# Two graph-attention gather loops: GpSimd executes a drain after every five indirect transfers

## Chip, cores and metric

The kernel runs on one core of a Trainium2 chip. The metric is the device time of one launch in microseconds (us). It was measured three times: 32817.18, 32843.47 (median) and 32866.0 us.

## What is computed

Four layers of a graph network work on 12,500 nodes with 16 features each and 400,000 edges sorted by their destination; after each layer stands a residual and a layer norm. The first layer is a graph attention network (GAT) of two attention steps, and only its two gathers are touched by the change:

```python
def _gat_layer(x, src, dst, W, a_s, a_d, b, heads, outc):
    h = (x @ W).reshape(N, heads, outc)
    alpha_s = (h * a_s).sum(-1)
    alpha_d = (h * a_d).sum(-1)
    e = jax.nn.leaky_relu(alpha_s[src] + alpha_d[dst], SLOPE)
    m = jax.ops.segment_max(e, dst, num_segments=N)
    p = jnp.exp(e - m[dst])
    z = jax.ops.segment_sum(p, dst, num_segments=N)
    alpha = p / (z[dst] + 1e-16)
    out = jax.ops.segment_sum(h[src] * alpha[:, :, None], dst, num_segments=N)
    return out.reshape(N, heads * outc) + b
...
h = jax.nn.selu(_gat_layer(x, src, dst, W1, a_src1, a_dst1, b1, H1, C1))   # 3 heads
h = jax.nn.selu(_gat_layer(h, src, dst, W2, a_src2, a_dst2, b2, H2, C2))   # 1 head
```

The other three layers (a graph convolution of two steps, a sheaf layer and a tensor-product layer) have gathers and scatters of their own.

## The kernel before

The edges are laid out as 128 lanes (one per SBUF partition) of `LANE` = 3125 columns, and worked on in `NCH` = 25 chunks of `CH` = 125 columns. `over_chunks` makes a loop of 12 pairs (one chunk in buffer 0, one in buffer 1) and writes the 25th chunk behind it.

`gat_gather` is the stage that the change touches. It is called twice, with the names `g1g` (table rows of 19 values: 16 features and 3 logits) and `g2g` (33 values). In each chunk:

- **GpSimd** (POOL) runs `gather_column_loop`: it waits until the buffer `G[b]` has been stored (`freed`), copies the chunk's source indices to `stage[b]` (line 489), waits for that copy, and issues 125 indirect transfers (line 493). Each reads 128 rows of the table `tab` in HBM, one per partition, at the indices in one column of `stage[b]`, and writes one column of `G[b]`. Each adds 16 to the semaphore `got[b]` when its data has landed. Between the 125 stands no wait.
- **VectorE** (DVE) first does a side job that has nothing to do with the gather (`histograms` in `g1g`: one-hot columns for degree counts, lines 690 and 692; `count_in_group` in `g2g`: ranks of edges, lines 995 to 1004), with TensorE. Then it waits until `got[b]` has all 125 transfers and runs a running maximum over the gathered logits (line 780).
- **SyncE** (SP) waits for that scan and stores `G[b]` and the maxima to HBM (line 804), which frees the buffer.

GpSimd's instructions are issued by its sequencer, which runs ahead of the engine: it decodes transfers, puts them into the engine's queue, and itself executes waits, branches and drains. An indirect transfer's row in the profile lasts while GpSimd generates its descriptors; the data lands later.

Every `nc.Block()` of the program ends with a DRAIN on each engine and a barrier of all engines. So the kernel before executes drains on GpSimd as well, but none inside a loop of transfers: behind the last of the 125 of a stage (line 762), behind the 100 transfers of `extract` (line 418), behind those of `spread` (line 461), of the sheaf layer's scatters (line 1350), and behind single ones in `mend_tables` (line 388) and `lane_carries` (line 331).

`gather_column_loop` is also called by `gcn_gather` (names `c1c` and `c2c`, 85 transfers in a chunk) and by `sheaf_edges` (`se`, 125); these calls stay as they are.

Of the kernel before, what the change touches and what calls it, by code (L numbers as in the profile page):

```python
# [30 lines left out]
CH = 125  # L31
NCH = LANE // CH
PAIRS = NCH // 2
GRP = 5
# [56 lines left out]
def over_chunks(eng, body, chain=None, per=0):  # L91

    with eng.Fori(0, PAIRS) as j:
        if chain:
            chain.enter(j, 2 * per)
        body(2 * j, 0, j)
        body(2 * j + 1, 1, j)
        if chain:
            chain.leave(PAIRS, 2 * per)
    body(NCH - 1, 0, PAIRS)  # L100


def cols(i, n=CH):
    return bass.ds(i * n, n)


def rows(ap, lane=LANE):

    return ap[0:P * lane, :].rearrange("(p c) f -> p c f", p=P)
# [373 lines left out]
    return k.spread_buf[0:n * F].rearrange("(r f) -> r f", f=F)  # L483


def gather_column_loop(g, k, i, j, b, table, G, stage, staged, freed, credit, got, index, count=CH):

    g.wait_ge(freed[b], (j + 1) * credit)
    g.tensor_copy(stage[b][:, 0:count], index[:, bass.ds(i * CH, count)]).then_inc(staged[b], 1)
    g.wait_ge(staged[b], j + 1)  # L490
    g.nop(nofuse=True)
    for t in range(count):
        g.indirect_dma_start(out=G[b][:, t, :], out_offset=None, in_=table,  # L493
                             in_offset=bass.IndirectOffsetOnAxis(ap=stage[b][:, t:t + 1], axis=0)
                             ).then_inc(got[b], 16)
# [249 lines left out]
def gat_gather(k, name, table, F, heads, edges, maxes, carry, side):  # L745

    FX = F - heads  # L750
    with ExitStack() as st:
        c = Ctx(k.nc, st)
        G = [c.sb(f"{name}_G{b}", [P, CH, F]) for b in range(2)]
        S = [c.sb(f"{name}_S{b}", [P, CH, heads]) for b in range(2)]
        stage = [c.sb(f"{name}_stage{b}", [P, CH], I32) for b in range(2)]
        neg = c.sb(name + "_neg", [P, CH])
        side = side(k, c, name + "h")
        staged = [c.sem(f"{name}_staged{b}") for b in range(2)]
        got = [c.pool_dma_sem(f"{name}_got{b}") for b in range(2)]
        stored = [c.sem(f"{name}_stored{b}") for b in range(2)]  # L760
        scanned, step = c.sem(name + "_scanned"), c.sem(name + "_step")
        with k.nc.Block() as block:
            @block.gpsimd
            def _(g):
                over_chunks(g, lambda i, b, j: gather_column_loop(
                    g, k, i, j, b, table, G, stage, staged, stored, 32, got, k.src_i))

            @block.vector
            def _(v):
                ch = Chain(v, step)  # L770
                ch(v.memset(carry[:, 0:heads], -BIG))
                side.vector_first(v)

                def chunk(i, b, j):
                    side.vector_groups(v, ch, i)
                    v.wait_ge(stored[b], (j + 1) * 32)
                    ch(v.tensor_scalar(neg[:, :], k.keep_d[:, cols(i)], 1.0, BIG, ALU.subtract, ALU.mult))
                    v.wait_ge(got[b], (j + 1) * (16 * CH))
                    for h in range(heads):
                        ch.loose(v.tensor_tensor_scan(S[b][:, :, h], neg[:, :], G[b][:, :, FX + h],  # L780
                                                      carry[:, h:h + 1], ALU.add, ALU.max))
                    ch.wait()
                    v.tensor_copy(carry[:, 0:heads], S[b][:, CH - 1, :]).then_inc(scanned, 1)
                    v.wait_ge(scanned, i + 1)
                over_chunks(v, chunk, ch, 1 + heads + side.groups * side.steps)
                side.vector_last(v)

            @block.tensor
            def _(pe):
                side.tensor_first(pe)  # L790
                over_chunks(pe, lambda i, b, j: side.tensor_groups(pe, i))

            @block.scalar
            def _(a):
                side.scalar(a)

            @block.sync
            def _(s):
                for b in range(2):
                    s.sem_inc(stored[b], 32)  # L800

                def chunk(i, b, j):
                    s.wait_ge(scanned, i + 1)
                    s.dma_start(edges.rearrange("p (c f) -> p c f", f=F)[:, cols(i), :],
                                G[b][:, :, :]).then_inc(stored[b], 16)
                    s.dma_start(rows(maxes)[:, cols(i), :], S[b][:, :, :]).then_inc(stored[b], 16)
                over_chunks(s, chunk)
                s.wait_ge(stored[0], 32 * (PAIRS + 2))
                s.wait_ge(stored[1], 32 * (PAIRS + 1))
# [83 lines left out]
def gcn_gather(k, name, table, values, left, scans, carry, side):  # L893

    with ExitStack() as st:
# [9 lines left out]
        with k.nc.Block() as block:  # L905
            @block.gpsimd
            def _(g):
                over_chunks(g, lambda i, b, j: gather_column_loop(
                    g, k, i, j, b, table, G, stage, staged, stored, 16, got, k.src_i, PCH))
# [400 lines left out]
def sheaf_edges(k, name, table, scans, messages, first, carry, w1, b1, w2, b2, direct, wide):  # L1310
# [6 lines left out]
    with ExitStack() as st:  # L1317
# [32 lines left out]
        with k.nc.Block() as block:  # L1350
            @block.gpsimd
            def _(g):
                def gather(i, b, j):
                    gather_column_loop(g, k, i, j, b, table, G, stage, staged, free, 1, got, k.src_i)

                def scatter(i, b, j):
                    scatter_column_loop(g, k, i, j, b, messages, M, rstage, rstaged, messaged, sent)
                for b in range(2):
                    g.sem_inc(mfree[b], 1)
                gather(0, 0, 0)  # L1360
                with g.Fori(0, PAIRS) as j:
                    gather(2 * j + 1, 1, j)
                    scatter(2 * j, 0, j)
                    gather(2 * j + 2, 0, j + 1)
                    release_messages(g, 0, j, sent, mfree)
                    scatter(2 * j + 1, 1, j)
                    release_messages(g, 1, j, sent, mfree)
                scatter(NCH - 1, 0, PAIRS)
                g.wait_ge(sent[0], 16 * SC * (PAIRS + 1))
# [926 lines left out]
```

## Time and profile before

| | us |
|---|---|
| median of three runs | 32843.5 |
| the profiled execution | 32805.3 |
| its span | 32803.6 |
| stage `g1g`: first transfer's start to last one's | 217.2 to 4405.3 |
| stage `g2g`: first transfer's start to last one's | 6159.9 to 10152.6 |
| GpSimd busy in the span | 22519.2 (69%) |
| VectorE busy in the span | 16302.6 (50%) |

The profile's page lists busy time by engine and the costliest groups of instructions. A group's line gives: line of the code, engine, operation, output and inputs by name, count, busy us in all, mean ns of one, and the idle time of its engine just before, with what ended it. `<-issue` there means that the engine waited for nothing that the profile shows. The names POOLq, ACTq and so on stand for the sequencer of an engine; DRAIN and EVENT_SEMAPHORE rows are its own and don't count as busy time.

### The profile page before, as it was taken

To read this page: it belongs to the slowest core of one execution; us is meant where nothing else is said; L and a number is where in the kernel's file an instruction comes from. 1 tells how busy PE (TensorE), PEld (TensorE's weight loads), DVE (VectorE), ACT (ScalarE), POOL (GpSimd) and SP (SyncE) were. 2 spreads that over 40 slices of the span, in tenths; PEclk is the share of its full clock that TensorE was granted. 3 is DMA by queue.
4 is the path that set the end of the run, shared out by engine and by line. 5 is a ranking of instruction groups with operands and counts; after the bars stand their busy time and mean duration, and the time that the engine had idled before them with its cause. 6 is when DMAs were issued, how large, how long until landed. Compare 5 with 4: busy or idle time off the path is not lost. (4 is left out here: it accounts for less than half of the span.)

```text
span 32803.6 us, 271822 instructions
## 1 busy us (share of the span) xinstructions
PE 13671.4 (42%) x71326; PEld 10460.0 (32%) x71326; DVE 16302.6 (50%) x34865; ACT 2588.5 (8%) x3901; POOL 22519.2 (69%) x20450
## 2 busy tenths in 40 slices
PE   2111100211110277775777445353535441666663
PEld 1111100211110166664666423232323230444442
DVE  4444439344443677775777534344444443444442
ACT  0000000000000000000000001010101010333330
POOL 5777750477775288885888677777777774777772
PEclk5555555555555588886888756666666665777775
DMA  3111113111112311111111100000000002000001
GB/s 54 16 16 16 16 11 144 17 27 27 27 28 49 106 32 32 32 30 22 34 31 34 21 14 11 14 11 14 11 14 11 14 10 60 17 17 13 17 11 56
DMA packets 1088986, 932.93 MB, mean 28 GB/s; under 512 B 580668, under 2 KB 1031892, under 8 KB 1063892
## 3 DMA queue, kind: packets, MB, share of 16 engines
q1 hardware_dynamic: 440100, 695.25, 7.2%
q0 software_dynamic: 646368, 201.76, 6.4%
q10 hardware_dynamic: 1872, 28.29, 0.2%
q8 instruction: 285, 4.67, 0.1%
q14 instruction: 361, 2.96, 0.0%
HBM read 497.08 MB, written 426.83 MB: 28 GB/s over the span
## 5 line engine op out<-in xcount | busy, mean ns | idle before, releaser
L493 POOL DMA_INDIRECT se_G<-tab,se_stage x3125 | 3328.5, 1065 | 1038.4 <-issue 1018.4
L493 POOL DMA_INDIRECT g1g_G<-tab,g1g_stage x3125 | 3143.9, 1006 | 1038.8 <-issue 1019.7
L1100 POOL DMA_INDIRECT messages<-pe_M,pe_rstage x2625 | 3199.1, 1219 | 859.7 <-issue 791.5
L493 POOL DMA_INDIRECT g2g_G<-tab,g2g_stage x3125 | 2949.0, 944 | 1038.2 <-issue 1019.2
L1100 POOL DMA_INDIRECT messages<-se_M,se_rstage x2625 | 3039.7, 1158 | 873.5 <-issue 792.5
L493 POOL DMA_INDIRECT c1c_G<-tab,c1c_stage x2125 | 2789.2, 1313 | 659.0 <-issue 640.1
L493 POOL DMA_INDIRECT c2c_G<-tab16b,c2c_stage x2125 | 2737.8, 1288 | 659.0 <-issue 640.1
L1497 PE MATMUL se_pTV<-ident,se_pair 128*32 128x128 f32 x3125 | 544.1, 315 | 4199.6 <-DVE se_pair L1404 4199.3
L711 PE MATMUL g1gh_acc<-g1gh_oh_hi,g1gh_oh_lo 128*128 128x100 bf16 x6250 | 634.0, 284 | 3488.1 <-DVE g1gh_oh_hi L692 3488.1
L1011 PE MATMUL g2gh_pB<-ident_b,src_lo 128*128 128x128 bf16 x2625 | 665.1, 286 | 3253.3 <-DVE rank L1004 3208.4
L1214 PE MATMUL c2cm_acc<-c2cm_hot,c2cm_part 128*128 128x512 f32 x6500 | 1712.0, 424 | 400.5 <-DVE c2cm_hot L1205 400.5
L1214 PE MATMUL c1cm_acc<-c1cm_hot,c1cm_part 128*128 128x512 f32 x6500 | 1728.1, 427 | 347.7 <-DVE c1cm_hot L1205 347.7
L1497 PEld LDWEIGHTS se_pTV<-ident,se_pair 128*32 128x32 f32 x3125 | 285.4, 106 | 4577.6 <-issue 4527.3
L999 DVE SCALAR_TENSOR_TENSOR g2gh_junk<-g2gh_pB,g2gh_src_f,earlier 128x128 f32<-128x128 f32 (+4 forms) x2625 | 1454.1, 615 | 431.8 <-PE g2gh_pB L1013 427.2
L711 PEld LDWEIGHTS g1gh_acc<-g1gh_oh_hi,g1gh_oh_lo 128*128 128x128 bf16 x6250 | 497.9, 139 | 3624.1 <-DVE g1gh_oh_hi L692 3624.1
L1403 DVE COPY se_pair<-se_G 128x80 f32 (+1 forms) x625 | 149.7, 240 | 2916.0 <-DMA se_G<-tab,se_stage 2777.4
L1214 PEld LDWEIGHTS c2cm_acc<-c2cm_hot,c2cm_part 128*128 128x128 f32 x6500 | 1332.7, 209 | 690.8 <-issue 390.0
L1214 PEld LDWEIGHTS c1cm_acc<-c1cm_hot,c1cm_part 128*128 128x128 f32 x6500 | 1345.0, 211 | 642.3 <-issue 339.9
L1708 DVE TENSOR_TENSOR pe_outer<-pe_X,pe_A 128x640 f32 x625 | 522.0, 835 | 1968.2 <-PE pe_pT L1736 1881.8
L1011 PEld LDWEIGHTS g2gh_pB<-ident_b,src_lo 128*128 x2625 | 274.5, 105 | 3456.3 <-issue 3356.4
L1743 PE MATMUL pe_pM<-p_wm,pe_outT 128*128 128x16 f32 x6250 | 905.1, 282 | 1062.1 <-ACT pe_outT L1770 1062.1
L1205 DVE TENSOR_SCALAR c2cm_hot<-c2cm_row,c2cm_first 128x512 fp32r<-128x512 f16 x3250 | 1312.5, 482 | 39.5 <-issue 36.5
(594 smaller groups left out, 33610.3 us busy)
## 6 DMA issues: line engine op xcount, KB each, us to landing
scans<-g1w_W SPq DMA_DIRECT2D x25, 3187.5 KB, 9.9
c1cm_row<-match SPq DMA_DIRECT2D x500, 128.0 KB, 3.0
c2cm_row<-match SPq DMA_DIRECT2D x500, 128.0 KB, 3.0
edges<-g2g_G SPq DMA_DIRECT2D x25, 2062.5 KB
g2w_G<-edges SPq DMA_DIRECT2D x25, 2062.5 KB, 11.6
scans<-g2w_W SPq DMA_DIRECT2D x25, 2062.5 KB, 7.3
g1g_G<-tab,g1g_stage POOLq DMA_INDIRECT x3125, 2.4
g2g_G<-tab,g2g_stage POOLq DMA_INDIRECT x3125
```

Source lines behind the costliest of these rows:

```text
L493: g.indirect_dma_start(out=G[b][:, t, :], out_offset=None, in_=table, in_offset=bass.IndirectOffsetOnAxis(ap=stage[b][:, t:t + 1], axis=0) ...
L711: mm = pe.matmul(acc[2 if o and direct else o][:, 0:NT], oh_lo[o][:, g, :], oh_hi[o][:, g, :], start=False, stop=True, skip_group_check=True)
L999: ins = v.scalar_tensor_tensor(out=junk[g][:, :], in0=pB[:, 0:(g + 1) * P], scalar=src_f[:, g:g + 1], in1=k.earlier[:, (GRP - 1 - g) * P:] ...
L1011: pe.matmul(pB[:, g * P:(g + 1) * P], k.src_lo[:, at].to_broadcast([P, P]), k.ident_b[:, :], start=True, stop=False)
L1100: g.indirect_dma_start(out=view, in_=M[b][:, DC + t, :], in_offset=None, out_offset=bass.IndirectOffsetOnAxis(ap=stage[b][:, t:t + 1], axis=0)
L1205: v.tensor_scalar(self.hot[m % 2][:, j, :], self.row[:, 0, m * BE * P:(m + 1) * BE * P], self.first[:, j:j + 1], None, ALU.is_equal).then_ ...
L1214: mm = pe.matmul(self.acc[m % 2][:, :], self.part[part][:, j * MR:(j + 1) * MR, :].rearrange("p r f -> p (r f)"), self.hot[m % 2][:, j, :] ...
L1403: ch(v.tensor_copy(pair[:, :, 0, :], G[b][:, at, 0:D]))
L1497: mm = pe.transpose(pT[:, g * P:(g + 1) * P], pair[:, g, :, :].rearrange("p n d -> p (n d)"), k.ident[:, :])
L1708: v.tensor_tensor(outer[:, :, :, :], bc(X[b][:, at, :], [P, GRP, D, DE], 3), bc(A[b][:, at, :], [P, GRP, D, DE], 2), ALU.mult).then_inc(ou ...
L1743: mm = pe.matmul(pM[:, g * D:(g + 1) * D], outT[:, g * P:(g + 1) * P], w[:, :], start=True, stop=True)
```

## The change

`gather_column_loop` gets a parameter `pace`, false unless given. With it, GpSimd's sequencer executes a `drain` before the transfers numbered 5, 10, ... 120 of a chunk (`GRP` = 5): 24 drains among 125 transfers. `gat_gather` passes it in both of its stages. No other instruction is added, removed or put elsewhere on any engine; code below is two lines further down.

```diff
-def gather_column_loop(g, k, i, j, b, table, G, stage, staged, freed, credit, got, index, count=CH):
+def gather_column_loop(g, k, i, j, b, table, G, stage, staged, freed, credit, got, index, count=CH, pace=False):
 
     g.wait_ge(freed[b], (j + 1) * credit)
     g.tensor_copy(stage[b][:, 0:count], index[:, bass.ds(i * CH, count)]).then_inc(staged[b], 1)
     g.wait_ge(staged[b], j + 1)
     g.nop(nofuse=True)
     for t in range(count):
+        if pace and t % GRP == 0 and t:
+            g.drain()
         g.indirect_dma_start(out=G[b][:, t, :], out_offset=None, in_=table,
                              in_offset=bass.IndirectOffsetOnAxis(ap=stage[b][:, t:t + 1], axis=0)
                              ).then_inc(got[b], 16)
@@ gat_gather @@
                 over_chunks(g, lambda i, b, j: gather_column_loop(
-                    g, k, i, j, b, table, G, stage, staged, stored, 32, got, k.src_i))
+                    g, k, i, j, b, table, G, stage, staged, stored, 32, got, k.src_i, pace=True))
```

## Rows read from the trace of the kernel before

**Rows 1.** The page: busy us (share) xinstructions, and the two gathers' groups.

```profile
PE 13671.4 (42%) x71326; PEld 10460.0 (32%) x71326; DVE 16302.6 (50%) x34865; ACT 2588.5 (8%) x3901; POOL 22519.2 (69%) x20450
...
L493 POOL DMA_INDIRECT g1g_G<-tab,g1g_stage x3125 | 3143.9, 1006 | 1038.8 <-issue 1019.7
...
L493 POOL DMA_INDIRECT g2g_G<-tab,g2g_stage x3125 | 2949.0, 944 | 1038.2 <-issue 1019.2
```

**Rows 2.** Waits of VectorE: who waited for what, us in total, times, longest.

```profile
DVE g1g_S L780 <- DMA g1g_G<-tab,g1g_stage: 1631.8, 25, 65.8
DVE g2g_S L780 <- DMA g2g_G<-tab,g2g_stage: 1494.1, 25, 60.9
```

**Rows 3.** Waits of GpSimd, same columns.

```profile
POOL g1g_G L493 <- issue: 1019.7, 3100, 3.4
POOL g2g_G L493 <- issue: 1019.2, 3100, 3.3
...
POOL c1c_G L493 <- issue: 640.1, 2100, 0.3
...
POOL g2g_stage L489 <- SPq L800: 247.5, 1, 247.5
POOL g1g_stage L489 <- SPq L800: 214.8, 1, 214.8
```

**Rows 4.** The tile g1g_G: ns min/median/max of a transfer, and issue to landing.

```profile
L493 POOL DMA_INDIRECT g1g_G<-tab,g1g_stage x3125: 938/945/1582, 217.2 to 4405.3; - x196
...
DMA to landing us min/median/max: 2.2/2.4/5.2
```

**Rows 5.** Timeline of GpSimd in g1g: start us, us, engine, line, operation [idle before].

```profile
699.99 0.94 POOL L493 DMA_INDIRECT g1g_G<-tab,g1g_stage  x1 [0.30 <-issue]
704.29 0.94 POOL L493 DMA_INDIRECT g1g_G<-tab,g1g_stage  x1 [3.35 <-issue]
705.54 0.94 POOL L493 DMA_INDIRECT g1g_G<-tab,g1g_stage  x1 [0.31 <-issue]
```

**Rows 6.** Line 762, end of the gather stages: count, ns min/median/max, first and last start.

```profile
L762 POOLq DRAIN  x2: 11842/11884/11926, 4396.3 to 10143.6; - x2
```

**Rows 7.** Timeline at the end of g1g, GpSimd and VectorE.

```profile
4405.27 0.95 POOL L493 DMA_INDIRECT g1g_G<-tab,g1g_stage  x1 [0.30 <-issue]
4407.74 1.28 DVE L780 TENSOR_TENSOR_SCAN g1g_S<-g1g_neg,carry,g1g_G 128x125 f32<-128x125 f32 x3 [65.08 <-DMA g1g_G<-tab,g1g_stage]
```

**Rows 8.** Line 388, a drain behind one transfer.

```profile
L388 POOLq DRAIN  x2: 2484/2502/2519, 4563.4 to 27502.4; - x2
```

**Rows 9.** Timeline around the first drain of line 388, GpSimd and VectorE.

```profile
4563.67 0.95 POOL L391 DMA_INDIRECT g1m_row<-g1m_tab,first_dst  x1 [88.06 <-PEq L388]
4565.87 0.15 DVE L399 CAST by_dst_mend_from<-g1m_row 128x1 int32<-128x1 f32 x1 [28.78 <-DMA g1m_row<-g1m_tab,first_dst]
```

**Rows 10.** Drains that begin after a wait for the landing: 2, 101 and 105 transfers.

```profile
L331 POOLq DRAIN  x9: 212/220/222, 4581.4 to 32336.2; - x9
...
L461 POOLq DRAIN  x4: 8306/8311/8313, 4889.6 to 28030.0; - x4
...
L1350 POOLq DRAIN  x1: 8640/8640/8640, 27303.8 to 27303.8; - x1
```

**Rows 11.** A drain behind an engine instruction without any transfer (line 595).

```profile
L595 POOLq DRAIN  x2: 294/303/312, 4414.8 to 4475.4; - x2
```

**Rows 12.** Timeline of GpSimd around that drain.

```profile
4414.82 0.21 POOL L604 IOTA g1o_idx<- 128x100 int32 x1 [8.59 <-ACTq L595]
```

**Rows 13.** Timeline of GpSimd at a chunk's border in g1g.

```profile
382.81 0.94 POOL L493 DMA_INDIRECT g1g_G<-tab,g1g_stage  x1 [0.30 <-issue]
383.76 0.29 POOL L489 COPY g1g_stage<-src_i 128x125 int32 x1
384.81 0.97 POOL L493 DMA_INDIRECT g1g_G<-tab,g1g_stage  x1 [0.76 <-POOL g1g_stage L489]
```

## The prediction, made before the changed kernel was run

> **What bounds the kernel now.** I read the page first: GpSimd is the busiest engine, and each of the two gathers holds it for 3125 transfers [rows 1]. An average says nothing of these two stages, so the second view is who waits for whom there. VectorE waits 25 times, once a chunk, for the last transfer to land: 1631.8 us in g1g and 1494.1 us in g2g, that is 65.3 and 59.8 us in each chunk [rows 2]. So VectorE's side job, with TensorE behind it, is done some 60 us before the gather is. GpSimd, on the other hand, waits for a buffer only once per stage, before its first chunk [rows 3]; all its other idle time is `issue`. Both stages are a row of transfers back to back, and whatever is added between two of them adds to the stage, hence to the kernel, as each stage ends in a barrier of all engines.
>
> The third view is the row of transfers itself. One lasts 945 ns in the median [rows 4], the next starts 0.30 us after its end [rows 5]. Two things deviate. In g1g the mean is 1006 ns instead of g2g's 944 [rows 1]: transfers that run beside the histograms take longer, 62 ns x 3125 = 194 us in all. And once a chunk there is a hole of 3.3 us [rows 3, 5]: with 3100 gaps of 0.305 us the issue time of g1g would be 945 us, it is 1019.7, so 25 holes cost 74 us, 3.0 each. The graph convolution with 85 transfers in a chunk has no such hole (longest 0.3) [rows 3]; the hole comes late in a chunk of 125, as if only so many transfers may be outstanding.
>
> **The change, step by step.** It adds 24 drains x 25 chunks x 2 stages = 1200, and moves nothing else. What one costs is how far it stretches the gap of 0.305 us between the fifth transfer and the next. No row of before shows a drain between transfers, but several show drains behind them.
>
> 1. *What a drain waits for.* At line 388 it stands behind one transfer. That row ends at 4563.67 + 0.95 = 4564.62; the drain started at 4563.4 and lasted 2.484, so it ends at 4565.9. VectorE, which waits for that data, starts at 4565.87 [rows 8, 9]. So the drain is held until the data has landed, 1.3 us past the end of the row. At line 762 it starts at 4396.3, about seven transfers of 1.25 us before the last one's start at 4405.27, and lasts 11.842: to 4408.1, 1.9 us past the last transfer's end at 4406.22 and 0.4 past the start of VectorE's scan at 4407.74, which needs that data [rows 6, 7]. From issue to landing a gather takes 2.4 us (2.2 at least) [rows 4], 1.45 past the end of its row. That is the first part: 1.45 us (1.25 at least).
>
> 2. *What it does with transfers that have landed.* Behind transfers that were already waited for, a drain takes 220 ns with 2 of them, 8311 with 101 and 8640 with 105 [rows 10]: about 82 ns for each that no drain has yet accounted for. Five would be 0.41 us. How much of it lies under the fifth one's landing isn't visible: line 388 shows next to nothing left over for one, line 762 0.4 us for a row of them [rows 6 to 9]. I take 0.25, between 0.05 and 0.5.
>
> 3. *How long GpSimd needs to start again.* With the drain nothing is left in the engine's queue. The border of a chunk is the nearest case: the copy ends at 384.05, the sequencer had been held by a wait for just that copy, and the next transfer starts 0.76 later and lasts 0.97 instead of 0.944 [rows 13]. There a semaphore had to come first and a nop was in between; I take 0.70 for the restart (0.65 to 0.76), and 0.024 for the longer first transfer.
>
> So the gap becomes 1.45 + 0.25 + 0.70 = 2.40 us instead of 0.305: 2.10 more, and 1200 x 2.10 = 2520 us. The ends of the parts give 1.25 + 0.05 + 0.65 - 0.305 = 1.65 (1980 us) and 1.45 + 0.5 + 0.76 - 0.305 = 2.40 (2890 us). Above that lies one more case: the hole of 3.35 us is itself a case in which GpSimd is held, as it seems by outstanding transfers, and starts again [rows 5]; 3.0 more each would be 3600 us. I stay with the sum, since its three parts have rows of their own and the hole stands behind over a hundred transfers rather than five.
>
> A rule speaks on step 1. The trace shows transfers of 945 ns that land 2.4 us after their start [rows 4]. The Trainium skill, page "Perfetto Trace Analysis", section "DMA Instruction — SWDGE (GPSIMD)", says that the profiler's end of such a row is the moment when the descriptors have been written and not when the data has moved; the trace agrees.
>
> What the change gives back, in three smaller terms. With at most five transfers outstanding the late hole should go: 2 x 74 = 148 us less. The first transfers after a restart are longer: 1200 x 0.024 = 29 us more. And in g1g fewer transfers run beside the histograms: a chunk is 4188/25 = 167.5 us, VectorE's side job takes 102 of it, which now covers some 76 transfers, each 102 ns too long (7.76 us a chunk). With 2.10 us in every group of five (5 x 1.35 + 2.10 = 8.86 us) the same 102 us cover 58 of them: 1.9 us less a chunk, 47 us in all. VectorE's and TensorE's own work isn't lengthened and stays hidden: its slack of 60 us in a chunk grows by 24 x 2.10 - 3 = 47. SyncE's stores have more time too. The sequencer reaches the next wait for a buffer later, but the buffers were never waited for.
>
> Sum: 2520 - 148 + 29 - 47 = 2354 us. Against the profiled execution, 32805.3 us, that is 35,159; the median of the runs lies 38 us above it, so the forecast is **35,200 us**, 7.2% slower.
>
> **Rivals.**
>
> *A drain waits for the engine, not for the data.* At line 595 there is a drain behind a plain IOTA: it starts at 4414.8, lasts 0.312 and so ends 0.08 us after the IOTA's end at 4415.03 [rows 11, 12]. If that were all, the gap would be 0.08 + 0.70 us, 0.48 more, 1200 x 0.48 = 576 us, and the late hole might stay: 33,420. Lines 388 and 762 speak against it: both drains outlast their last transfer by 1.3 and 1.9 us [rows 6 to 9]. The Trainium skill, page "PSUM — Partial Sum Buffer", section "Engine vs sequencer instructions", says that a drain "waits for the engine to go fully idle"; read with the row's end as idle, that is this rival.
>
> *The full hole at every drain.* If the 3.35 us is the price of any complete stop [rows 5], the gain from the hole is the same and the sum is 3600 - 148 + 29 - 60 = 3421 us: 36,260. For it speaks that the hole is a stop in this very loop; against it that at line 762 the part before the restart was 1.9 us [rows 6, 7], with which the gap would be 2.6.
>
> *Faster: the drains are free and only the hole goes.* If the sequencer could account for landed transfers while the engine still has some in its queue, the 1200 stops would cost nothing, the 25 holes in each stage would vanish, and the kernel would take 148 us less: 32,695 (0.45% faster). It decides at 148 / 1200 = 0.12 us: a drain has to cost less than that. Against it: at line 762 the drain was begun eight transfers early and yet held until the last had landed [rows 6, 7], so the queue does run empty; and the restart alone is five times that price.
>
> *The drains aren't executed as written.* Then nothing changes: 32,840. The rows of lines 388 and 762 are the same instruction in the same queue, so I see no reason for it.
>
> **How the numbers follow.** The likeliest case (data awaited, own bounds 1980 - 166 and 2890 - 166 us, that is 34,660 to 35,570) has 0.76; the full hole 0.12; the engine-only drain 0.08; free or not executed 0.04. The range takes in the first two: 34,650 to 36,300. Faster by over 0.2%: 0.02; within 0.2%: 0.02; slower: 0.96. (0.2% is about what a measurement of this kernel can tell from no change.)
>
> **What would show it.** A sequencer row DRAIN x1200 in the gather's line; a transfer behind each drain with some 2.4 us of idle before it, and no hole of 3.3 at one place of a chunk; issue time of 600 x 2.4 + 2500 x 0.305, some 2200 us, in each stage in place of 1020; chunks of about 215 us in g1g and 207 in g2g; VectorE's wait for the gather at about 112 and 107 us a chunk; mean transfer in g1g below 1006 ns, in g2g near 949; the stages `c1c`, `c2c` and `se` as before. Gaps of 0.8 us would mean the engine-only drain, gaps of 3.3 the full hole, gaps of 0.3 with no row DRAIN in the loop that nothing happened.

## The result: 7.3% slower

| | before | with drains |
|---|---|---|
| median of 8 runs, us | 32844.95 | 35231.62 |
| lowest to highest | 32817.18 to 32866.0 | 35195.5 to 35258.82 |
| span of the profiled execution | 32803.6 | 35231.4 |

The ratio is 1.0726, with a 95% interval from 1.0715 to 1.0738. The forecast was 35,200 us.

The page of the changed kernel has these groups for the two gathers, where [rows 1] stood before (the loop's transfer is now on line 495):

```profile
PE 13659.1 (39%) x71326; PEld 10466.0 (30%) x71326; DVE 16302.8 (46%) x34865; ACT 2585.4 (7%) x3901; POOL 22478.6 (64%) x20450
...
L495 POOL DMA_INDIRECT g1g_G<-tab,g1g_stage x3125 | 3094.8, 990 | 2244.4 <-issue 2224.8
L495 POOL DMA_INDIRECT g2g_G<-tab,g2g_stage x3125 | 2947.7, 943 | 2271.1 <-issue 2252.1
```

All engines execute as many instructions as before, and their busy time is the same within 0.2%; only idle time of GpSimd was added. Its issue time went from 1019.7 to 2224.8 us in g1g and from 1019.2 to 2252.1 us in g2g, 2438 us in all. Busy time fell by 49 us in g1g. The difference, 2388 us, is the whole result (the medians are 2387 apart). From their first transfer's start to the last one's, the two stages take 2388 us more as well. The spans of the two profiled executions lie 2428 us apart; the other 40 us are in parts of the program that the change doesn't touch.

The new row of the sequencer (count, ns min/median/max, first and last start):

```profile
L494 POOLq DRAIN  x1200: 5622/6048/11603, 220.6 to 12532.5; - x172
```

A drain starts some 4.4 us before the end of the fifth row, while transfers are still queued, so its 6.0 us aren't its price. The price is the gap behind each fifth transfer, seen in the timeline of GpSimd in g1g, which answers to [rows 5]:

```profile
385.04 0.94 POOL L495 DMA_INDIRECT g1g_G<-tab,g1g_stage  x1 [0.30 <-issue]
386.29 0.94 POOL L495 DMA_INDIRECT g1g_G<-tab,g1g_stage  x1 [0.30 <-issue]
389.67 0.94 POOL L495 DMA_INDIRECT g1g_G<-tab,g1g_stage  x1 [2.43 <-issue]
390.91 0.94 POOL L495 DMA_INDIRECT g1g_G<-tab,g1g_stage  x1 [0.31 <-issue]
```

Over all 600 gaps of a stage the median is 2.39 us in g1g and 2.41 in g2g. The records of the trace split it: the drain ends 1.68 us (g1g) and 1.70 us (g2g) past the end of the fifth row, and the next transfer starts 0.707 us after the drain. The hole of 3.3 us before the 114th transfer is gone.

The waits, which answer to [rows 2] and [rows 3]: VectorE's first, then GpSimd's.

```profile
DVE g1g_S L782 <- DMA g1g_G<-tab,g1g_stage: 2787.0, 25, 131.3
DVE g2g_S L782 <- DMA g2g_G<-tab,g2g_stage: 2717.5, 25, 113.3
```

```profile
POOL g2g_G L495 <- issue: 2252.1, 3100, 5.9
POOL g1g_G L495 <- issue: 2224.8, 3100, 7.6
...
POOL se_G L495 <- issue: 1018.6, 3100, 3.3
POOL c1c_G L495 <- issue: 640.1, 2100, 0.3
```

VectorE waits 111 and 109 us a chunk for the gather instead of 65 and 60: its slack took up nothing of the added time, since GpSimd had set the pace before. The gathers that got no drains (`se`, `c1c`) have the issue time that they had.

### The profile page after: what moved, and what is told of

Read it like the earlier page. It is cut to its first block and busy times, and to the rows that moved or that the text cites. A ratio compares the mean times of both kernels' runs of the same rounds, so it can differ in the third digit from the quotient of the medians.

```text
span 35231.4 us, 273022 instructions
## 1 busy us (share of the span) xinstructions
PE 13659.1 (39%) x71326; PEld 10466.0 (30%) x71326; DVE 16302.8 (46%) x34865; ACT 2585.4 (7%) x3901; POOL 22478.6 (64%) x20450
## 5 line engine op out<-in xcount | busy, mean ns | idle before, releaser
L495 POOL DMA_INDIRECT g1g_G<-tab,g1g_stage x3125 | 3094.8, 990 | 2244.4 <-issue 2224.8
L495 POOL DMA_INDIRECT g2g_G<-tab,g2g_stage x3125 | 2947.7, 943 | 2271.1 <-issue 2252.1
L495 POOL DMA_INDIRECT se_G<-tab,se_stage x3125 | 3329.8, 1066 | 1038.6 <-issue 1018.6
L1207 DVE TENSOR_SCALAR c1cm_hot<-c1cm_row,c1cm_first 128x512 fp32r<-128x512 f16 x3250 | 1312.4, 482 | 40.0 <-issue 37.0
```

The costliest lines, as they stand in the source:

```text
L1207: v.tensor_scalar(self.hot[m % 2][:, j, :], self.row[:, 0, m * BE * P:(m + 1) * BE * P], self.first[:, j:j + 1], None, ALU.is_equal).then_ ...
```

## Experiments

Every run is compared with runs of the kernel before on the same chip. The first four shared one chip, where the kernel before took 32,864 us; the last four another, where it took 32,733 us. The expectations count from 32,845 us, so what is compared with them is the difference from the kernel before. Medians are compared, and ratios have their 95% interval. Edits are shown in part, against the changed kernel, and those with two semaphores against the kernel before.

### A nop in place of each drain

```diff
         if pace and t % GRP == 0 and t:
-            g.drain()
+            g.nop(nofuse=True)
```

> Each of the 1200 drains is replaced by a nop that only the sequencer executes. Theory (what costs is that GpSimd is held until its transfers have landed, and then has to be started again): a nop holds nothing, the gap between transfers stays 0.305 us and the hole of 3.3 us before the 114th transfer of a chunk stays: 32,845 us within 30. Rival (more instructions in the loop cost by themselves, in fetching or decoding): issue time of the two stages rises above 1020 us each, and the kernel keeps part of the 2390 us.

Measured: 32,851.5 us against 32,864.3, ratio 0.9997 (0.9988 to 1.0007). The waits of GpSimd are those of [rows 3]:

```profile
POOL g1g_G L495 <- issue: 1018.8, 3100, 3.4
POOL g2g_G L495 <- issue: 1018.6, 3100, 3.3
```

1200 more instructions on the sequencer cost nothing that can be measured. The price is what a drain waits for.

### A wait for the landing in place of each drain

```diff
         if pace and t % GRP == 0 and t:
-            g.drain()
+            g.wait_ge(got[b], j * (16 * count) + 16 * t)
+            g.nop(nofuse=True)
```

> Each drain is replaced by a wait of GpSimd's sequencer on the semaphore that the transfers raise when they have landed, for all transfers before this place, and a nop. Theory: landing (1.45 us past the row's end) and restart (0.70) remain, the accounting of five transfers (0.25) goes: gap 2.2 us instead of the 2.4 with drains, 1.9 more than before, 1200 x 1.9 = 2280, less some 45 for fewer transfers beside the histograms: 35,080 us, and the hole of 3.3 us before the 114th transfer stays, since only a drain accounts for transfers. Rival (the hole comes from transfers that haven't landed): no hole, 34,930. Rival (the drain has a price of its own, not the landing): gaps of about 0.8 us, 33,400.

Measured: 35,202.3 us, ratio 1.0715 (1.0697 to 1.0732), within the noise the same as with drains. Timeline of GpSimd late in a chunk of g1g:

```profile
853.50 0.94 POOL L496 DMA_INDIRECT g1g_G<-tab,g1g_stage  x1 [2.19 <-DMA g1g_G<-tab,g1g_stage]
854.75 0.94 POOL L496 DMA_INDIRECT g1g_G<-tab,g1g_stage  x1 [0.30 <-issue]
856.00 0.94 POOL L496 DMA_INDIRECT g1g_G<-tab,g1g_stage  x1 [0.30 <-issue]
860.28 0.94 POOL L496 DMA_INDIRECT g1g_G<-tab,g1g_stage  x1 [3.34 <-issue]
861.52 0.94 POOL L496 DMA_INDIRECT g1g_G<-tab,g1g_stage  x1 [0.30 <-issue]
864.61 0.94 POOL L496 DMA_INDIRECT g1g_G<-tab,g1g_stage  x1 [2.14 <-DMA g1g_G<-tab,g1g_stage]
```

The gap behind five transfers is 2.18 us in the median (2.20 in g2g), 0.21 below the drain's; so 2.2 of the drain's 2.4 us are landing and restart, and 0.2 are its own. The hole of 3.3 us stays where it was, before the 114th transfer, though 110 of the 113 before it had been waited for: it isn't the amount of data under way that opens it. The time rose by 2338 us where 2235 were expected. The mean gap is 2.23 and 2.27 us rather than 2.2 (below, under what wasn't expected), and the 45 us by which transfers beside the histograms were to gain didn't come: their mean in g1g is 1005 ns, as before.

### A drain after every 25

```diff
-        if pace and t % GRP == 0 and t:
+        if pace and t % 25 == 0 and t:
             g.drain()
```

> A drain before the transfers 25, 50, 75 and 100 of a chunk: 200 drains instead of 1200. Theory (a drain accounts 0.082 us for each transfer since the last one, partly under the landing): 25 transfers are 2.1 us, the stop lasts 2.1 to 2.6 us past the row's end, the gap is 2.8 to 3.3 us, 2.5 to 3.0 more than before: 500 to 600 us, less 148 for the hole that goes: 33,190 to 33,300. Rival (a drain has one price, the 2.1 us that it cost behind five): 420 - 148 = 270 us: 33,115.

Measured: 33,380.3 us, ratio 1.0161 (1.0144 to 1.0178): 516 us slower where 350 to 450 were expected, and not the 270 of a fixed price. Timeline of GpSimd around a drain before the 51st transfer of a chunk in g2g, and the waits:

```profile
6811.53 0.94 POOL L495 DMA_INDIRECT g2g_G<-tab,g2g_stage  x1 [0.30 <-issue]
6815.59 0.94 POOL L495 DMA_INDIRECT g2g_G<-tab,g2g_stage  x1 [3.11 <-issue]
```

```profile
POOL g1g_G L495 <- issue: 1279.3, 3100, 8.0
POOL g2g_G L495 <- issue: 1277.7, 3101, 4.9
```

Three of the four gaps in a chunk are 3.2 us in the median, within the expectation. The first is 4.85 us in all chunks but the first of a stage: it accounts for 50 transfers, as the last 25 of the chunk before had met no drain. Those 48 x 1.6 us, some 78 us, are what the expectation lacked; the border of a chunk accounts for nothing.

### One drain in a chunk

```diff
-        if pace and t % GRP == 0 and t:
+        if pace and t == 60:
             g.drain()
```

> One drain in a chunk, before transfer 60: 50 drains in all. Theory (0.082 us for each transfer since the last stop): 60 transfers are 4.9 us, with the restart a gap of 5.7, 5.4 more than before, 50 x 5.4 = 270, less 148 for the hole that goes: 32,965. Rival (one price of 2.1 us a drain): 105 - 148 = 43 us less: 32,800, faster than before by 0.13%.

Measured: 32,977.7 us, ratio 1.0034 (1.0021 to 1.0046), 113 us slower where 120 were expected. In g2g, around the drain:

```profile
6609.37 0.94 POOL L495 DMA_INDIRECT g2g_G<-tab,g2g_stage  x1 [0.30 <-issue]
6615.98 0.94 POOL L495 DMA_INDIRECT g2g_G<-tab,g2g_stage  x1 [5.67 <-issue]
```

The gap grows with the number of transfers since the last drain, and the hole is gone, so even a single drain costs more here than it gives back. One thing didn't fit: 65 transfers of the chunk before stood open as well, so that 125 came together before the drain, and yet it accounted for only 60 and no hole appeared. The next two runs are on this.

### Two semaphores in a chunk, no drain

Here `late` is the second pair of semaphores and `HALF_CH` is 63.

```diff
...
-                             ).then_inc(got[b], 16)
+                             ).then_inc((late if late and t >= HALF_CH else got)[b], 16)
...
-                    v.wait_ge(got[b], (j + 1) * (16 * CH))
+                    v.wait_ge(got[b], (j + 1) * (16 * HALF_CH))
+                    v.wait_ge(late[b], (j + 1) * (16 * (CH - HALF_CH)))
```

> No drain; in both attention gathers the transfers from the 64th of a chunk on raise a second semaphore, and VectorE waits for both. The holes so far (at the 114th transfer of a chunk in the kernel before, in the one with nops and in the one with waits; none with 85 transfers in a chunk, none with a drain at the 60th though 65 + 60 were issued between two drains) fit this theory: about 113 transfers may be unaccounted; when that number is reached, those that share the oldest semaphore are accounted for, and the engine runs dry only if the transfers being queued use that same semaphore. Then two semaphores in a chunk leave no hole: 2 x 25 x 2.98 = 149 us less than before, 32,700. Rival (whoever reaches the number stops, whatever the semaphores; the border of a chunk clears it): the hole stays before the 114th transfer, the time as before, 32,850.

Measured: 32,616.0 us against 32,732.8, ratio 0.9963 (0.9949 to 0.9977): faster than before. The waits of GpSimd:

```profile
POOL g2g_G L494 <- issue: 945.2, 3100, 0.3
POOL g1g_G L494 <- issue: 945.2, 3100, 0.3
```

3100 gaps are now 0.305 us each and none is longer. Issue time fell by 74 us in each stage, 148 of the 149 expected; the medians show 117, with 149 inside the interval.

### The copy of the indices split, one semaphore

```diff
-    g.tensor_copy(stage[b][:, 0:count], index[:, bass.ds(i * CH, count)]).then_inc(staged[b], 1)
-    g.wait_ge(staged[b], j + 1)
+    first = 65 if pace else count
+    g.tensor_copy(stage[b][:, 0:first], index[:, bass.ds(i * CH, first)]).then_inc(staged[b], 1)
+    g.wait_ge(staged[b], 2 * j + 1 if pace else j + 1)
     g.nop(nofuse=True)
     for t in range(count):
-        if pace and t % GRP == 0 and t:
-            g.drain()
+        if pace and t == 65:
+            g.tensor_copy(stage[b][:, t:count], index[:, bass.ds(i * CH + t, count - t)]).then_inc(staged[b], 1)
+            g.wait_ge(staged[b], 2 * j + 2)
+            g.nop(nofuse=True)
```

> No drain and one semaphore per buffer as before; the copy of the source indices is split, so that GpSimd does a second copy and a wait for it before the 66th transfer of a chunk, as at a chunk's border. Theory of the semaphores: a border accounts for nothing, the hole stays before the 114th transfer, and 50 more borders of 1.06 instead of 0.305 us cost 38 us: 32,885. Rival (a border clears the count): no hole, 112 us less: 32,740.

Measured: 32,734.1 us in one run, beside 32,732.8. The hole is still there, before the 114th transfer of a chunk:

```profile
6636.69 0.95 POOL L498 DMA_INDIRECT g2g_G<-tab,g2g_stage  x1 [0.31 <-issue]
6640.93 0.94 POOL L498 DMA_INDIRECT g2g_G<-tab,g2g_stage  x1 [3.30 <-issue]
```

A second copy and wait don't clear the count. The stages got longer by 25 and 24 us, from first to last start: about 19 us are 25 more borders at the expected 0.755 us each, and transfers last 1 to 2 ns longer on this chip (the kernel before was profiled on another). One run can't show that in the total, where 38 us more were expected.

### Two semaphores in the sheaf layer's gather too

Edit: the same lines in `sheaf_edges`.

> As with two semaphores in both attention gathers, and the same in the sheaf layer's gather. VectorE waits there 24 times, 2777 us in all, for the gather, so GpSimd sets that stage's time too. Theory of the semaphores: 25 more holes of 2.98 us go, 224 us less than before in all, 32,630. Rival (the number is reached in the scatter or just behind it, whose transfers share a semaphore and have only just been issued, and a hole opens there): no more than the first version's 149 us.

Measured: 32,504.3 us, ratio 0.9930 (0.9917 to 0.9944), 228 us faster than before where 224 were expected. It is the fastest version here. In this run's waits the first row is the sheaf layer's gather, of which [rows 3] has no row; it stands above with drains, 1018.6 us:

```profile
POOL se_G L494 <- issue: 972.2, 3111, 2.7
POOL g2g_G L494 <- issue: 945.2, 3100, 0.3
POOL g1g_G L494 <- issue: 945.1, 3100, 0.3
```

In the run with two semaphores in the attention gathers alone, the first row reads:

```profile
POOL se_G L494 <- issue: 1045.3, 3111, 3.3
```

The comparison is with this row, since the view counts the same 3111 gaps in both, 11 of them at borders of a chunk: 73 us less, 25 holes of 2.9 us. No hole opened in the scatter.

### A drain after every transfer

```diff
-        if pace and t % GRP == 0 and t:
+        if pace and t:
             g.drain()
```

> A drain before every transfer but the first of a chunk: 6200 drains. Theory (a drain ends 0.04 us + 0.042 us a transfer after the landing, which is 1.45 us past the row's end; restart 0.708): each gap is 2.24 us, 1.94 more than before, 12,000 us, less 148 for the hole and 50 to 190 for transfers beside the histograms: 44,600. Rival (most of a drain's price goes with the number of transfers it accounts for, 2.1 us for five): 6200 x 0.42 = 2600 us: 35,300.

Measured: 44,489.6 us in one run, 11,757 more than the kernel before, where 11,755 were expected. In g2g:

```profile
12944.85 0.95 POOL L495 DMA_INDIRECT g2g_G<-tab,g2g_stage  x1 [2.20 <-issue]
12947.98 0.95 POOL L495 DMA_INDIRECT g2g_G<-tab,g2g_stage  x1 [2.19 <-issue]
```

Behind one transfer the gap is nearly that behind five: the price goes with the number of stops, as long as each has few transfers to account for.

## Why the prediction came out right, and which of its readings did not hold

**What bounds the stages** was read rightly from VectorE's waits [rows 2]: GpSimd alone set the time, and the added idle time of 2438 us came through one to one, less what the transfers gained.

**What a drain waits for** (step 1) was the step that carried the sum, and it held. The rows behind it were few: two drains at line 388 and two at line 762 [rows 6 to 9]. The wait for the landing in place of the drain shows that the same 2.2 us are there without any drain; the nop shows that they aren't there without a wait. So the engine-only rival (gaps of 0.8 us) falls, and so do the free drains: 1200 drains cost 2.1 us each, where 0.12 would have been break-even. On GpSimd, behind indirect transfers, a drain ended 1.68 us past the end of the last row. The Trainium skill, page "PSUM — Partial Sum Buffer", section "Engine vs sequencer instructions", says that a drain "waits for the engine to go fully idle". Read with the row's end as idle, that is 1.68 us too short here, and the measurement decides.

**What it does with landed transfers** (step 2) was taken as 0.25 us between bounds of 0.05 and 0.5; the drain against the wait gives 0.21, and the drain's end, 1.68 us past the row's, lies 0.24 behind the landing (1.44 in g1g with drains, in the median). Gaps behind drains that account for 1, 5, 25, 50 and 60 transfers (2.2, 2.4, 3.2, 4.85, 5.67 us) fit one rule, an estimate from these runs: 0.71 for the restart, plus 0.04 + 0.042 a transfer, plus the landing of 1.45 us or 0.041 a transfer, whichever is longer.

That 0.25 came so near was partly luck, as one of its two rows was misread. Line 762 was taken for a drain behind a whole row of transfers [rows 6, 7]. With 125 of them to account for, at the prediction's own 0.082 us each, it would have ended some 10 us past the last row, and not 1.9. By the reading of the hole that is given at the end, the hole had accounted for 113 and only 12 were left, for which the rule gives 2.0. The drain that ends `extract` wasn't read for the prediction. It stands behind 100 transfers, too few for a hole, and ends 8.2 us past the last of them; the kernel before, transfer and drain (4695.3 + 23.05 against 4709.22 + 0.94):

```profile
4709.22 0.94 POOL L427 DMA_INDIRECT g1e_gs<-maxes,g1e_si  x1 [0.30 <-issue]
L418 POOLq DRAIN  x9: 23038/23050/23063, 4695.3 to 32450.2; - x9
```

**The restart** (step 3) was 0.707 us where 0.70 was taken from a chunk's border [rows 13]. The term that came with it, a first transfer of 0.97 instead of 0.944 us, was wrong: 29 us were added for it, and the transfers behind a drain last 0.94 us as the others do.

**The full hole at every drain** (rival, 36,260) falls: with drains the gaps are 2.4 us, not 3.3. The hole is a thing of its own.

**What the change gives back.** The hole did go, 149 us, as the sum had it. Its cause was only guessed at ("as if only so many transfers may be outstanding"), and the run with waits shows that outstanding isn't the word: waited-for transfers count until something accounts for them. The transfers of g1g gained 49 us where 47 were forecast, and 59 of a chunk run beside the histograms where 58 were, each 0.10 us too long as before. But with waits in place of the drains just as few run beside them, and each takes 0.13 us too long, so that the sum is that of before. Fewer neighbours is therefore not the whole reason, and that 49 came so near 47 doesn't show that this term was understood; it stays open what sets the length of a transfer beside VectorE.

**The sum.** Of 2388 us the forecast had 2354. The gaps added 2587 us instead of 2520, since their mean is 2.44 and 2.48 us and not the median; the 29 us for first transfers weren't there. Both misses are small and of opposite sign.

## To carry to other kernels

A drain on GpSimd inside a row of indirect transfers is a wait for their data and a restart: here it costs 1.9 us behind one transfer, 2.1 behind five, 2.9 behind 25 and 5.4 behind 60. Before adding one to a loop, look at who waits for that loop, and at the drains that the kernel has already: those at the ends of its blocks showed most of the price beforehand. And a hole that comes at the same place of every long row of transfers is worth a look at the semaphores they raise: a second one removed it, where drains cost 2587 us of gaps for the same 149.

## What wasn't expected

**The hole before the 114th transfer.** All runs fit this reading: some 113 transfers may stand unaccounted; at that number the sequencer accounts for the group that raises the oldest semaphore, and GpSimd runs dry only if this is the group being queued. The runs with two semaphores and the one with a split copy were made to tell it from "whoever reaches the number stops" and from "a border clears the count", and both of these fell.

Two more things in the traces bear the reading out. Counted through a whole run, it gives a hole for each gather of 125 on one semaphore without drains and none elsewhere: 75 in the kernel before, 25 with drains or with two semaphores in the attention gathers (those of the sheaf layer), none with two semaphores in all three. That is what stands in the traces. And the drain that ends a stage tells how many transfers are left: with two semaphores 62 should be, not 12, and the same drain ends 5.1 us past the last row instead of 2.0 (the rule: 5.2). In g1g of that run (4312.7 + 20.127 against 4326.78 + 0.95):

```profile
4326.78 0.95 POOL L494 DMA_INDIRECT g1g_G<-tab,g1g_stage  x1 [0.30 <-issue]
L764 POOLq DRAIN  x2: 20127/20127/20127, 4312.7 to 9987.7; - x2
```

One might also think that a hole opens wherever a large group is accounted for at once. By the reading, the sheaf layer's 105 scatters are accounted for before the ninth transfer of the next gather; the gaps there are 0.31 us, so size alone doesn't do it. What the sequencer does inside wasn't looked at, and why a hole lasts 3.3 us is open: a drain behind 113 would take some 10 by the rule.

For the number there is an estimate from the Trainium skill. The Trainium skill, page "SBUF — State Buffer", section "SBUF size: 192, 224, or 256?", sets aside 16 KiB a partition for the descriptor rings. The Trainium skill, page "DMA: Bandwidth & Descriptors", has 16 bytes a descriptor (section "Terms") and, for a transfer of 1 MiB to 128 partitions, 9 of them per DMA engine in each direction (section "The descriptor swizzle"). The trace agrees with the 9: a transfer of g2g leaves 16 packets of 1056 bytes, which is 8 rows of 33 values, and 16 packets of 4 bytes. If each engine's ring lies in one partition, 16384 / 16 / 9 = 113.8 transfers fit, and the hole stands before the 114th. No run varied the number of descriptors, so the agreement in 113 isn't shown to be more than that.

**Landing isn't constant.** The first drain of a chunk costs more, 4.1 us of gap in the median of g2g, as SyncE's store of the chunk before is under way. GpSimd and SyncE at the start of a chunk with drains:

```profile
7527.57 0.97 POOL L495 DMA_INDIRECT g2g_G<-tab,g2g_stage  x1 [0.76 <-POOL g2g_stage L489]
...
7528.89 0.36 SPq L806 DMA_DIRECT2D edges<-g2g_G  x1
...
7532.60 0.94 POOL L495 DMA_INDIRECT g2g_G<-tab,g2g_stage  x1 [0.30 <-issue]
7537.64 0.94 POOL L495 DMA_INDIRECT g2g_G<-tab,g2g_stage  x1 [4.09 <-issue]
```

The first chunk of g2g, with no store before it, has a gap of 2.4 us there. With waits instead of drains the same gap is 4.0 us, so it is the data that is late and not the drain. In g1g the gaps reach 7.6 us in the first chunk, while ScalarE's 13 stores of zeros run. In the kernel before nobody waited for one transfer, so none of this could be seen in its time; a drain turns each late landing into idle time of GpSimd.
